# Attention with a routed feed-forward layer: query stacks zeroed in place, their transfers on two queues, early steps placed anew

## The chip, the cores and the metric

The kernel runs on one core of one Trainium2 chip. The time is the device time of the whole kernel in microseconds (us), the median of the runs; lower is better. TensorE does the matmuls (PE in the profile), VectorE (DVE) and ScalarE (ACT) evacuate PSUM, GpSimd (POOL) works on SBUF alone, SyncE (SP) only issues DMAs. ScalarE's and SP's queues issue the DMAs that matter here.

## What is computed

The input is x of 8 batches, 512 positions, 128 features. The output is x plus attention plus a routed feed-forward layer, both on the layer norm of x without scale or shift:

```python
xn = (x - mean(x)) / sqrt(var(x) + 1e-5)
q, k, v = split(xn @ qkv_w.T + qkv_b)          # 16 heads of 8 features
q, k = apply_rope(q), apply_rope(k)
attn = softmax(where(causal, -inf, q @ k.T / sqrt(8)))
a = (attn @ v) @ out_w.T + out_b
g = softmax(xn @ gate_w)                        # 8 experts, the two best per token
y_e = gelu(xn @ w1[e] + b1[e]) @ w2[e] + b2[e]
out = x + a + sum over the two best e of share_e * y_e
```

## The kernel before

**Groups and periods.** Four heads are a group, four groups a batch, 32 groups in all. The attention of one group is a period, of six pairs of chunks of scores. In a period, TensorE computes for group g the transposed scores into the banks `st` (line L1238), which ScalarE exponentiates into `probs` (L757) and TensorE multiplies with v (L1294). In the same pairs TensorE computes the untransposed scores of the group two periods on, into the two slots `wk` (L1250), and VectorE reduces them to row maxima `nm` (L900 to L911). The two slots alternate, so pair p waits for the reduction of pair p - 2. The `st` banks are a ring of three, whose order is written out in `RING_PRO` and `ring_of`; the order of the `wk` slots is in `PRO` and `slots_of`.

**Stacks.** The scores matmuls have 32 rows per head. The 8 features of a head stand there as a high and a low half, in three combinations, so that the products have more precision than one fp32r matmul. Row kind 3 of the query stack holds the negated row maxima (high and low half, in two of its eight rows) and zeros in the rest; in the key stack it holds ones, set once on POOL (L561). A batch's q and k are rotated (`rope_qk`), then split into `halves` (`split_qk`: a cast, L884, and a subtraction, L886, on VectorE; from batch 2 on `split_high` on ScalarE and `split_low` on VectorE). `put_pieces` (L416) copies `halves` into the stack of a group: three pieces of 128 KB for q and k, and one of 64 KB of zeros into row kind 3 of q. The semaphore `stacked[i]` counts 16 per piece; the split of the next batch waits until all four stacks have their pieces, since `halves` exists once. `stacks` exist twice, for even and odd batches.

**Maxima.** `max_rows` takes the maxima of a group, which TensorE turned into 16 rows beside pair 1 of the next period, splits them, and adds one to `mrow_done`. `put_mrows` on SP stores them to `m_dram` (L440), waits, and loads them into the query stack (L447), which the group's transposed scores need.

**Before the first period.** The x of each batch is loaded by SP. VectorE computes the statistics (`measure`: L847, L850, L852), POOL the inverse root (`root`: L539), VectorE normalises batches 0 to 3 (L858) and POOL batches 4 to 7 (L581). TensorE runs `keep_busy` fillers that nothing reads, turns xn (L1345), and projects q, k and v of batches 0 and 1. Batch 0 is rotated and split on VectorE. SP then issues pieces 0 and 1 of the four stacks, ScalarE pieces 2 and 3 and after them the evacuations of batches 2 and 3. Sixteen fillers, then `first_scores(0)` and `first_scores(1)` with their reductions. Between the two, VectorE runs `measure(6)` and `measure(7)`; the maxima of group 0 are turned beside pair 1 of group 1, so VectorE must first reduce that pair (`first_reduced`). POOL rotates batch 1 between normalising batches 5 and 6.

**Beside the first periods.** Period 0: batches 4 to 7 are turned (pairs 1, 2, 4, 5) and batch 1 split (pairs 3 and 5). Period 1: gate and logits. Periods 1 to 5: `route_beside` finds the two experts of each token, the places and the counts in small VectorE steps; POOL's `find_places` follows in period 4, and from period 5 on POOL scatters the rows to `xg_dram`. Before that, `xg_dram` must be cleared: ScalarE issues twelve clears of 384 KB from the tile `blank`, four each at the head of its exponentials in periods 0, 1 and 2 (L718). The experts run between periods 15 and 16. SP's list for a period is `put_mrows(period + 1)`, then the outputs and stacks due.

## Time and profile before

| | us |
|---|---|
| median of 3 runs | 579.27 |
| the three runs | 583.04, 579.27, 579.06 |
| the profiled execution, its time | 583.36 |
| its span, first to last instruction | 581.5 |
| TensorE busy | 504.3 (87%) |
| VectorE busy | 392.4 (67%) |
| ScalarE busy | 338.0 (58%) |
| POOL busy | 224.0 (39%) |
| mean granted clock of TensorE | 0.949 |

The profile is of one execution on the chip. Busy time is the time in which an engine had an instruction running; matmuls overlap, so a busy TensorE is not one at its peak. The granted clock is in parts of 2.4 GHz: 1.0 is 2.4 GHz and 0.5 is 1.2 GHz. A row of the timeline merges equal instructions that follow each other (x8); idle time before it stands in brackets, with what ended it, and a name with q (ACTq, SPq, DVEq) is an engine's queue, that is its sequencer.

### The profile page before, as it was taken

Reading aid. Unit: us, or ns where it says so; the run is one execution under the profiler, and the core shown is the slowest. Engines: PE = TensorE matmul, PEld = TensorE weight load, DVE = VectorE, ACT = ScalarE, POOL = GpSimd, SP = SyncE. Lnnn points to the kernel's source line nnn. Section 1 sums busy time; section 2 is a strip of 40 time slices with the busy share of each in tenths; the row PEclk is TensorE's granted clock in tenths of the full one; section 3 lists DMA queues with packets and bytes.
Section 4 is the critical chain, followed back from the end, with each engine's and each line's share of the span. In section 5 each row is a group of like instructions: output and inputs, shape, how many; then the busy total and the mean of one; then the engine's idle time right before and its main releaser. Section 6 shows DMA issues by size and latency. Waiting matters only on the chain.

```text
span 581.5 us, 13653 instructions
## 1 busy us (share of the span) xinstructions
PE 504.3 (87%) x4565; PEld 321.5 (55%) x4565; DVE 392.4 (67%) x827; ACT 338.0 (58%) x846; POOL 224.0 (39%) x238
## 2 busy tenths in 40 slices
PE   6867778888888888879999999999978988888886
PEld 4623333334444443459999999996444344444443
DVE  5956655787766767655666656665778778878843
ACT  1301654456666666656666666666765675665673
POOL 4499520058878878300000000000671583343350
PEclk8955995899999999989999999999999999999999
DMA  8270461220363154432222222220312423311121
GB/s 225 45 191 4 122 179 52 65 67 32 102 171 100 62 151 135 167 80 63 67 68 66 65 63 68 67 63 26 87 44 80 104 55 92 111 51 44 27 64 42
DMA packets 57844, 48.96 MB, mean 84 GB/s; under 512 B 8128, under 2 KB 47168, under 8 KB 57664
## 3 DMA queue, kind: packets, MB, share of 16 engines
q1 hardware_dynamic: 42768, 33.20, 20.7%
q0 software_dynamic: 4096, 8.40, 5.1%
q10 hardware_dynamic: 10928, 6.68, 4.1%
q8 instruction: 31, 0.51, 0.4%
q14 instruction: 21, 0.17, 0.1%
HBM read 17.38 MB, written 16.19 MB: 58 GB/s over the span
## 4 chain that ended last, share of the span: by engine, by line
PE 63%; DVE 20%; ACT 5%; issue 5%; SPq 2%; DMA 2%; ACTq 1%; DVEq 1%; POOL 1%; POOLq 0%
PE po L1294 12%; PE st L1238 11%; PE st L1459 11%; PE st L1259 7%; PE wk L1468 5%; PE st L1468 5%; PE wk L1276 4%; DVE nm L900 4%; ACT probs L757 4%; DVE nm L911 4%; DVE nm L905 3%; SPq L416 2%; DVE nm L907 2%; PE wk L1263 2%; PE st L1314 2%
## 5 line engine op out<-in xcount | busy, mean ns | idle before, releaser
L757 ACT ACTIVATE probs<-st 128x384 f32<-128x384 f32 (+1 forms) x384 | 181.0, 523 | 135.7 <-PE st L1259 124.1
L911 DVE TENSOR_REDUCE nm<-wk 128x2 f32<-128x1024 f32 (+2 forms) x129 | 122.6, 953 | 27.5 <-PE wk L1276 26.3
L1238 PE MATMUL st<-stack 32*128 32x512 f32 (+3 forms) x512 | 94.4, 403 | 51.1 <-DVEq L909 21.0
L1238 PEld LDWEIGHTS st<-stack 32*128 32x128 f32 x512 | 45.6, 188 | 139.9 <-ACT probs L757 89.4
L808 ACT ACTIVATE scratch<-st,scratch 128x128 f32<-128x128 f32 x284 | 80.9, 368 | 50.2 <-PE st L1459 50.2
L1250 PE MATMUL wk<-stack 32*128 32x512 f32 (+3 forms) x512 | 94.2, 406 | 8.2 <-ACTq L678 4.2
L572 POOL TENSOR_TENSOR scratch<-scratch,rope_sb 128x512 f32<-128x512 f32 x14 | 17.9, 1276 | 196.1 <-ACT scratch L671 190.3
L1294 PE MATMUL po<-probs,v_sb 128*9 128x512 f32 (+3 forms) x1024 | 88.9, 443 | 0.0
L637 POOL DMA_INDIRECT late<-y_dram,place x64 | 60.7, 949 | 67.7 <-DVE acc L1161 54.7
L1459 PE MATMUL st<-scratch 128*128 128x128 f32 x568 | 80.1, 285 | 4.3 <-ACT scratch L801 3.1
L1459 PEld LDWEIGHTS st<-scratch 128*128 128x128 f32 x568 | 70.6, 195 | 8.1 <-issue 3.5
L630 POOL DMA_INDIRECT xg_dram<-xn_room,place x64 | 62.4, 976 | 18.9 <-issue 18.9
L900 DVE TENSOR_REDUCE nm<-wk 128x2 f32<-128x512 f32 x64 | 44.3, 692 | 35.4 <-PE wk L1276 32.6
L1276 PE MATMUL wk<-maskb,identb 128*128 128x128 bf16 (+1 forms) x384 | 63.3, 249 | 0.0
L1259 PE MATMUL st<-maskt,identb 128*128 128x128 bf16 (+1 forms) x384 | 63.1, 247 | 0.0
L1250 PEld LDWEIGHTS wk<-stack 32*128 32x128 f32 x512 | 45.5, 195 | 11.8 <-DVE nm L911 5.5
L1112 DVE COPY scratch<-xn_room 128x516 f32 x71 | 30.4, 429 | 29.3 <-issue 27.9
L905 DVE TENSOR_REDUCE nm<-wk 128x2 f32<-128x768 f32 x31 | 29.7, 957 | 27.4 <-PE wk L1276 27.4
L1259 PEld LDWEIGHTS st<-maskt,identb 128*128 128x128 bf16 x384 | 22.0, 98 | 36.7 <-issue 29.4
L1116 DVE COPY late<-w_sb 128x640 f32 x71 | 35.0, 494 | 10.0 <-DVE attn L940 0.3
L1468 PE MATMUL st<-late,scratch 128*128 128x128 f32 x288 | 39.0, 280 | 0.4 <-issue 0.4
L1276 PEld LDWEIGHTS wk<-maskb,identb 128*128 128x128 bf16 x384 | 31.3, 100 | 12.0 <-issue 9.7
(136 smaller groups left out, 660.5 us busy)
## 6 DMA issues: line engine op xcount, KB each, us to landing
stack<-halves SPq DMA_DIRECT2D x92, 128.0 KB
xg_dram<-late ACTq DMA_DIRECT2D x12, 384.0 KB, 4.3
late<-xg_dram SPq DMA_DIRECT2D x71, 64.0 KB, 1.8
y_dram<-scratch SPq DMA_DIRECT2D x71, 64.0 KB, 1.6
xn_room<-in_w_dram SPq DMA_DIRECT2D x1, 2064.0 KB, 7.8
acc<-in_x_dram SPq DMA_DIRECT2D x8, 256.0 KB, 5.3
w_sb<-in_w_dram SPq DMA_DIRECT2D x8, 256.0 KB
stack<-zeros SPq DMA_DIRECT2D x28, 64.0 KB
```

Source lines behind the costliest of these rows:

```text
L630: nc.gpsimd.indirect_dma_start(xg_dram[:, :], bass.IndirectOffsetOnAxis(place[:, c, t:t + 1], 0), xn[:, t, :], None).then_inc(tokens_scatt ...
L757: nc.scalar.activation(probs[i % 2][:, 2 * gp + h, at:at + w], st[:, n % ST_BANKS, 0:w], ACT.Exp, scale=SCALE).then_inc(st_free, 1)
L808: last = nc.scalar.activation(h[k.p][:, c, :], h_ps[k.p][:, c * P:c * P + P], ACT.Gelu, bias=w1_e[k.p][:, F + c:F + c + 1])
L900: nc.vector.tensor_reduce(nm[i % 2][:, 1, g], both, AX.XY, ALU.max, negate=True).then_inc(second_tiles, 1)
L911: nc.vector.tensor_reduce(dst, src, AX.X, ALU.max, negate=True).then_inc(wk_free[w], 1)
L1238: last = nc.tensor.matmul(st[:, (n + h) % ST_BANKS, col:col + width], k[r, i_k, kt * P:kt * P + P], q[r, i_k, kt * P:S], start=piece == 0, ...
L1250: nc.tensor.matmul(out, q[r, i_q, j * P:j * P + P], k[r, i_q, 0:width], start=piece == 0, stop=False, skip_group_check=True)
L1259: nc.tensor.matmul(diag, identb[:, :], mask, start=False, stop=True, skip_group_check=True).then_inc(st_full, 1)
L1276: last = nc.tensor.matmul(diag, identb[:, :], mask, start=False, stop=True, skip_group_check=True)
L1294: last = nc.tensor.matmul(po[32 * g:32 * g + HD + 1, kt * P:S], v_sb[b.n % 2][:, kt, 4 * i + g, :], probs[i % 2][:, g, o:o + w], start=kt ...
L1459: last = nc.tensor.matmul(h_ps[k.p][:, c * P:c * P + P], w1_e[k.p][:, c * P:c * P + P], xgT[k.p][:, :], start=True, stop=True)
L1468: last = nc.tensor.matmul(y_ps[k.p][:, 0:D], h[k.p][:, c, :], w2_e[k.p][:, c * D:c * D + D], start=c == 0, stop=c == FC - 1)
```

## The change

- **Zeros.** VectorE sets both query stacks to zero at its very start (`q_zeroed`). For batches 0 and 1 the zero piece is left out, so a stack has three pieces; `landed` gives the counts that the waits need. From batch 2 on there are four, as before.
- **Two queues.** For batch 0 SP issues all three pieces of stack 0 and pieces 0 and 1 of the others; ScalarE issues piece 2 of stacks 1 to 3, behind the evacuations of batches 2 and 3.
- **POOL.** The key stacks are set to ones ahead of `root(0)`, `root(1)` follows `root(0)` ahead of the masks, and batch 1 is rotated ahead of normalising batch 4.
- **First maxima.** Group 0's maxima are turned into a bank of the `st` ring (`turn_first`, ring entry `ROW`), behind pair 0 of group 1, and split by `first_rows` before group 1's reductions. The ring is one entry longer, and the two `y_ps` banks of the experts change places.
- **Statistics.** `measure(6)` and `measure(7)` go behind pairs 2 and 4 of group 1.
- **Batch 1.** It is split at pairs 0 and 2 of period 0. Its stacks 0 and 1 are issued in period 0, 2 and 3 in period 1 (before: 0 in period 0, the rest in period 1).
- **Batch 2.** Its cast to the high half moves from ScalarE to VectorE (`split_qk` at pair 2 of periods 2 and 3).
- **Clears.** They move from ScalarE's queue to SP's: eight in period 2, two in each of periods 3 and 4.
- **Fillers.** `keep_busy(24)` ahead of the first turn of x becomes `keep_busy(44)`.

```diff
 CLEAR = 6
-PIECES = 4 * 16
+CLEARS = {2: range(8), 3: range(8, 10), 4: range(10, 12)}
+PIECES = (3 * 16, 4 * 16)
 ADD_AT = (2, 3, 4, 5)
...
     return sum(GATHERS[:late_by]) + GATHERS[late_by] * sum(p < pair for p in ADD_AT) // len(ADD_AT)
...
+def landed(batches):
...
+    return PIECES[0] * min(batches, 2) + PIECES[1] * max(batches - 2, 0)
...
-RING_PRO = [("QK"[k], h, b) for b in range(2) for k in range(2) for h in range(2)]
+RING_PRO = [("QK"[k], h, b) for b in range(2) for k in range(2) for h in range(2)] + ["ROW"]
 RING_START = [len(RING_PRO)]
...
         first = slot(("S", 0, 0), Batch(EXPERTS_AT))[0]
-        h_ps, y_ps, xT_ps = [st[:, k] for k in range(2)], [st[:, 2], wk[:, 1 - first, 0]], [po, wk[:, 1 - first, 1]]
+        h_ps, y_ps, xT_ps = [st[:, k] for k in range(2)], [wk[:, 1 - first, 0], st[:, 2]], [po, wk[:, 1 - first, 1]]
...
         zeros_set = sem("zeros_set")
+        q_zeroed = sem("q_zeroed")
         first_reduced = sem("first_reduced")
...
-                wait(sp, stacked[i], b.at(PIECES * b.n, PIECES))
-                put_pieces(sp, b.n, i, range(4))
+                wait(sp, stacked[i], landed(b.n))
+                put_pieces(sp, b.n, i, range(3 if b.n < 2 else 4))
...
-                sp.wait_ge(stacked[i], PIECES * (n + 1))
+                sp.wait_ge(stacked[i], landed(n + 1))
                 for r in range(2):
...
             sp.wait_ge(ones_set, 2)
+            sp.wait_ge(q_zeroed, 2)
             sp.wait_ge(split, 2)
-            for i in range(NI):
+            put_pieces(sp, 0, 0, range(3))
+            for i in range(1, NI):
                 put_pieces(sp, 0, i, (0, 1))
             put_mrows(0)
...
+            def clear(k):
+                sp.dma_start(xg_dram[k * P:(k + CLEAR) * P, :].rearrange("(k p) d -> p k d", p=P),
+                             blank[:, :, :]).then_inc(slots_cleared, 16)
...
                         store_out(OUT_AT[period])
-                    if period == 0:
-                        stack(Batch(1), 0)
-                    if period == 1:
-                        for k in range(1, NI):
-                            stack(Batch(1), k)
+                    if period < 2:
+                        stack(Batch(1), 2 * period)
+                        stack(Batch(1), 2 * period + 1)
                     if i == 0 and 0 < b.n and b.n + 1 < NB:
...
                         stack(b.plus(2), 1)
+                    if period in CLEARS:
+                        sp.wait_ge(blank_set, 1)
+                        for k in CLEARS[period]:
+                            clear(CLEAR * k)
                     if W2_AT <= period < W2_AT + E:
...
+            for t in stack_k:
+                nc.gpsimd.memset(t.bitcast(F32), 1.0).then_inc(ones_set, 1)
             root(0)
+            root(1)
             nc.gpsimd.memset(maskb[:, :, :], 0.0).then_inc(pool_consts_set, 1)
...
             nc.gpsimd.tensor_copy(identb[:, :], ident[:, :]).then_inc(pool_consts_set, 1)
-            root(1)
             nc.gpsimd.memset(blank[:, :, :], 0.0).then_inc(blank_set, 1)
...
             root(2)
-            for t in stack_k:
-                nc.gpsimd.memset(t.bitcast(F32), 1.0).then_inc(ones_set, 1)
             root(3)
...
+            rope_qk(Batch(1), 0)
+            rope_qk(Batch(1), 1)
             for b in range(POOL_NORM, NB):
-                if b == POOL_NORM + 2:
-                    rope_qk(Batch(1), 0)
-                    rope_qk(Batch(1), 1)
                 root(b)
...
             evac_qk(Batch(1), 1, "pro")
-            act.wait_ge(zeros_set, 1)
-            act.wait_ge(ones_set, 2)
-            act.wait_ge(split, 2)
-            for i in range(NI):
-                put_pieces(nc.scalar, 0, i, (2, 3))
             for b in range(2, POOL_NORM):
                 evac_xt(b)
-
-            def clear(k):
-                nc.scalar.dma_start(xg_dram[k * P:(k + CLEAR) * P, :].rearrange("(k p) d -> p k d", p=P),
-                                    blank[:, :, :]).then_inc(slots_cleared, 16)
+            act.wait_ge(ones_set, 2)
+            act.wait_ge(q_zeroed, 2)
+            act.wait_ge(split, 2)
+            for i in range(1, NI):
+                put_pieces(nc.scalar, 0, i, (2,))
...
                 for p in range(NI):
-                    wait(act, stacked[p], b.at(PIECES * b.n, PIECES))
+                    wait(act, stacked[p], landed(b.n))
                 nc.scalar.activation(high[k], qk[:, k], ACT.Copy).then_inc(high_ready, 1)
...
                 for i in range(NI):
-                    if b.n == 0 and i < 3:
-                        act.wait_ge(blank_set, 1)
-                        for k in range(4 * i, 4 * i + 4):
-                            clear(CLEAR * k)
                     if b.n == 1 and i == 0:
...
                         evac_qk(b.plus(2), i, halves=(0,))
-                    if i in (2, 3) and most:
+                    if i in (2, 3) and most and b.n > 0:
                         split_high(b.plus(2), i - 2)
...
         def _(dve):
+            for t in stack_q:
+                nc.vector.memset(t.bitcast(F32), 0.0).then_inc(q_zeroed, 1)
             nc.vector.memset(po[:, :], 0.0).then_inc(v_ones_set, 1)
...
                 for p in range(NI):
-                    wait(dve, stacked[p], b.at(PIECES * b.n, PIECES))
+                    wait(dve, stacked[p], landed(b.n))
                 nc.vector.tensor_copy(high[k], qk[:, k]).then_inc(high_ready, 1)
...
                                         ALU.add).then_inc(acc_done, 1)
...
+            def first_rows():
...
+                n = ring("ROW", None, "pro")
+                dve.wait_ge(st_full, n + 1)
+                src = st[0:G * TJ, n % ST_BANKS, 0:P]
+                nc.vector.tensor_copy(mrow[0][:, 0, :], src).then_inc(mrow_high_ready, 1)
+                dve.wait_ge(mrow_high_ready, 1)
+                nc.vector.tensor_tensor(mrow[0][:, 1, :], src, mrow[0][:, 0, :].bitcast(F32),
+                                        ALU.subtract).then_inc(st_free, 1)
+                dve.wait_ge(st_free, n + 1)
+                dve.sem_inc(mrow_done, 1)
...
                 maxima(0, None, 0, pair, "pro")
-            measure(6)
-            measure(7)
+            first_rows()
             for pair in range(PAIRS):
-                maxima(1, None, 1, pair, "pro", pair == 1)
-                if pair == 1:
-                    dve.wait_ge(first_reduced, 1)
-                    max_rows(0, ("S", 1, 1), None, "pro")
+                maxima(1, None, 1, pair, "pro")
+                if pair in (2, 4):
+                    measure(5 + pair // 2)
...
                         if pair == 1 and more:
-                            dve.wait_ge(first_reduced, period + 2)
+                            dve.wait_ge(first_reduced, period + 1)
                         if pair == 1 and period + 1 < GROUPS:
                             max_rows(period + 1, ("S", i, 1), b)
-                        if period == 0 and pair in (3, 5):
-                            split_qk(b1, pair // 4)
+                        if period == 0 and pair in (0, 2):
+                            split_qk(b1, pair // 2)
                         if pair == 2 and i in (2, 3) and b.n + 2 < NB:
-                            split_low(b.plus(2), i - 2)
+                            (split_low if b.n > 0 else split_qk)(b.plus(2), i - 2)
                         if pair == 3 and i == 3 and b.n > 0:
...
             pe.wait_ge(ident_ready, 1)
-            keep_busy(24)
+            keep_busy(44)
             turn_x(0)
...
             def wait_stack(g):
-                pe.wait_ge(stacked[g % NI], PIECES * (g // NI + 1))
+                pe.wait_ge(stacked[g % NI], landed(g // NI + 1))
...
+            def turn_first():
...
+                n = ring("ROW", None, "pro")
+                pe.wait_ge(st_free, n + 1 - ST_BANKS)
+                pe.wait_ge(nm_done, 1)
+                nc.tensor.matmul(st[0:G * TJ, n % ST_BANKS, 0:P], nm[0][:, :, :].rearrange("p j g -> p (j g)"),
+                                 ident[:, :], start=True, stop=True).then_inc(st_full, 1)
+                pe.wait_ge(st_full, n + 1)
+                pe.sem_inc(maxima_turned, 1)
...
                 for pair in range(PAIRS):
-                    scores(g, None, g, pair, "pro", g - 1 if pair == 1 and g > 0 else None)
+                    scores(g, None, g, pair, "pro")
+                    if g == 1 and pair == 0:
+                        turn_first()
```

## Rows read from the trace of the kernel before

**Rows 1.** The page, TensorE's granted clock in 40 slices.

```profile
PEclk8955995899999999989999999999999999999999
```

**Rows 2.** Timeline 8 to 24 us; start, duration, engine, line; idle time before.

```profile
8.40 1.27 DVE L858 TENSOR_SCALAR xn_room<-acc,mv,rstd 128x128 f32<-128x128 f32 x4
...
11.21 1.76 DVE L858 TENSOR_SCALAR xn_room<-acc,mv,rstd 128x128 f32<-128x128 f32 x4 [1.54 <-POOL rstd L539]
...
15.40 3.56 POOL L561 MEMSET stack<- 128x2048 f32 x2
...
15.59 3.40 DVE L852 TENSOR_SCALAR rstd<-mv 128x4 f32<-128x4 f32 x1
...
19.07 0.69 DVE L871 TENSOR_TENSOR scratch<-scratch 128x512 f32<-128x512 f32 x1
...
20.86 0.68 DVE L868 TENSOR_TENSOR scratch<-scratch,rope_sb 128x512 f32<-128x512 f32 x1
...
23.37 0.69 DVE L886 TENSOR_TENSOR halves<-scratch,halves 128x512 fp32r<-128x512 f32 x1
```

**Rows 3.** Timeline 24 to 33 us.

```profile
24.16 7.23 SPq L416 DMA_DIRECT2D stack<-halves  x8
...
26.66 1.91 PE L1351 MATMUL wk<-ident 128*128 128x128 f32 x16
...
32.01 1.31 ACT L676 ACTIVATE xnT<-wk 128x512 f32<-128x512 f32 x2 [7.83 <-issue]
...
32.80 0.80 PE L1250 MATMUL wk<-stack 32*128 32x512 f32 x2 [4.22 <-ACTq L678]
```

**Rows 4.** Timeline 41 to 52 us.

```profile
41.25 0.87 DVE L847 BATCH_NORM_STATS2 stats<-acc 128x6 f32<-128x128 f32 x4
...
46.78 0.35 SPq L440 DMA_DIRECT2D m_dram<-mrow  x1
...
51.05 0.80 PE L1238 MATMUL st<-stack 32*128 32x512 f32 x2 [0.52 <-DMA stack<-m_dram]
```

**Rows 5.** Timeline of PE, 80 to 114 us.

```profile
80.30 0.50 PE L1238 MATMUL st<-stack 32*128 32x512 f32 x2 [0.46 <-ACT probs L757]
...
84.13 0.44 PE L1238 MATMUL st<-stack 32*128 32x384 f32 x2 [2.02 <-ACT probs L757]
...
91.78 0.79 PE L1238 MATMUL st<-stack 32*128 32x512 f32 x2 [1.38 <-ACT probs L757]
...
99.14 0.80 PE L1238 MATMUL st<-stack 32*128 32x512 f32 x2 [0.48 <-DVEq L909]
...
102.24 0.65 PE L1238 MATMUL st<-stack 32*128 32x384 f32 x2
...
113.55 0.50 PE L1238 MATMUL st<-stack 32*128 32x512 f32 x2
```

**Rows 6.** Timeline of PE, start and end of period 6.

```profile
138.68 0.49 PE L1238 MATMUL st<-stack 32*128 32x512 f32 x2 [0.81 <-DVEq L909]
...
150.81 0.49 PE L1238 MATMUL st<-stack 32*128 32x512 f32 x2 [0.83 <-DVEq L909]
```

**Rows 7.** The chain that ended last; start, us, what.

```profile
88.19 2.43 DMA stack<-zeros
```

**Rows 8.** Timeline 0 to 12 us.

```profile
0.92 0.48 DVE L839 MEMSET po<- 128x512 f32 x1 [0.77 <-PEq L1537]
...
1.56 5.38 PE L1351 MATMUL wk<-ident 128*128 128x128 f32 x24 [1.56 <-POOL ident L533]
...
5.62 0.87 DVE L847 BATCH_NORM_STATS2 stats<-acc 128x6 f32<-128x128 f32 x4 [3.93 <-DMA acc<-in_x_dram]
...
9.73 0.66 PE L1345 MATMUL wk<-ident,xn_room 128*128 128x128 f32 x4 [2.78 <-DVE xn_room L858]
```

**Rows 9.** Windows; stretch, length, granted clock, DMA share, GB/s.

```profile
68.00:69.00 1.00, 1.00 1.15 347
```

**Rows 10.** The page, DMA issues; count, KB each, us to landing.

```profile
xg_dram<-late ACTq DMA_DIRECT2D x12, 384.0 KB, 4.3
```

## The prediction, made before the changed kernel ran

> **What bounds the kernel now.** I began with the forty slices of the page, 14.5 us each [rows 1]. The granted clock is 0.8 to 1.0 nearly everywhere; it is 0.5 in slices 3 and 4 (29 to 58 us) and in slice 7 (87 to 102). The experts, and the periods from number 5 on, keep their instructions under the change, so I read the first 120 us alone: the timeline, beside the chain of waits. Four things are to be seen there.
>
> First, the front of VectorE's list [rows 2]. Normalising batch 1 starts at 11.21, after 1.54 us of idle time ended by `root(1)` of POOL, and takes 1.76 us against 1.27 for batch 0. At 15.40 POOL starts the two memsets of `stack_k` (3.56 us). A four-column add of VectorE that starts at 15.59 then takes 3.40 us and everything behind it is held; the first rope reaches its sum at 19.07, though its products cost 0.68 each (20.86). Batch 0's split ends at 24.06 (23.37 + 0.69).
>
> Second, the road from that split to the first scores [rows 3]. SP issues eight transfers in 7.23 us. ScalarE issues eight more and only then evacuates batches 2 and 3, at 32.01; the first scores matmul waits 4.22 us for ScalarE's queue and starts at 32.80, 8.74 us after the split.
>
> Third, the row maxima of group 0 [rows 4]. They leave for the stack at 46.78 and TensorE waits for them at 51.05, where period 0 begins. Before that VectorE does the statistics of batches 6 and 7 (from 41.25, 2.8 us), and splits the rows only after two pairs of group 1.
>
> Fourth, the periods [rows 5]. I take a period from the first `L1238` matmul of its first pair to the next one's. Periods 0 and 1 together last 80.30 - 51.05 = 29.25 us, period 2 18.84, period 3 14.41. Period 6, the same place in the next batch as period 2, lasts 12.13 [rows 6]. Period 2 has two holes: TensorE waits 2.02 us at 84.13 for exponentials that stand behind four clears on ScalarE, and 1.38 us at 91.78, because ScalarE's `split_high` waited for the last `stack<-zeros` of batch 1, issued at 88.19 and 2.43 us on its way [rows 7]. Slice 7 of the clock lies behind these holes.
>
> **Part 1, to the split of batch 0.** `root(1)` moves ahead of the masks: 1.54 us of idle goes, and the 1.76 - 1.27 = 0.49 that normalising lost beside POOL's memsets. With `stack_k` set at the start, the sum of rope comes 0.1 + 2 x 0.68 = 1.46 after the add began, where it took 19.07 - 15.59 = 3.48: 2.0 less. Together 4.0. I give back 0.4 because the memsets of `blank` and `zeros` now fall beside batch 2's small add: 3.6 (bounds 2.5 and 4.0), so the split ends near 20.45.
>
> Two things must hold [rows 8]. The memsets of `stack_q` lie on VectorE ahead of the first statistics, which start when x lands, at 5.62. The trace has no such memset; the nearest row is 0.48 us for 512 columns, so 4 x 0.48 = 1.9 each, 3.9 for both from 0.92 on, and 0.8 for the three small ones behind them: 5.6, no cost. The bounds are nothing and 0.6 us, if the rate is a sixth worse than that row; a gain is excluded, since nothing starts before x lands. The other is `keep_busy(44)`. The 24 fillers took 5.38 us, 0.224 each; sixteen later ones take 1.91, 0.119 each [rows 3]. So the first ran at 1.2 GHz. The turn of x at 9.73 took 0.165 for each of its four, so the clock rose in between. If the other twenty fillers run at 2.4 GHz they end at 6.94 + 2.4 = 9.3, ahead of the turn, and cost nothing; if at 1.2 GHz, at 11.4, 1.7 us late. I take the first. What they buy is that the projections of batch 0 find the clock up; without it ScalarE's evacuation would hold the earlier rope, and some 1.3 of the 3.6 would be lost.
>
> The same held add bears on the memsets. The Trainium skill (SBUF — State Buffer, "Who interferes with whom") says that VectorE and GpSimd share a pair of ports which the first comer holds for its whole instruction, and that a VectorE instruction with at most one SBUF input outside the two-port modes does not contend. The held add at 15.59 agrees with the first; by the second the two engines' memsets at the start run side by side, and no row here shows that. If they excluded each other, it would be rival (b).
>
> **Part 2, split to the first scores.** ScalarE's evacuations now precede its transfers. TensorE is ready when normalising 2 and 3, their turns and sixteen fillers are through: 26.66 + 1.91 = 28.57 in the trace, less 3.6, is 24.97. Stack 0 has three pieces, first on SP: 3 x 0.90 (7.23 / 8) and the landing of 2.43 give 20.45 + 5.1 = 25.6, less where the other queue is silent. I take 25.3: 7.5 us gained here (bounds 7.2 and 7.8). The zero pieces are hidden or gone; ScalarE's three transfers and SP's other six have until 33, for group 1.
>
> **Part 3, to period 0.** VectorE was through with group 0 41.25 - 32.80 = 8.45 us after the first scores: now 33.75. Turning the rows costs some 0.7 and splitting them 0.6, so `put_mrows(0)` starts at 35.0 and not at 46.78, and the rows are in 4.27 later, as before, at 39.3. That wait is gone; late next is VectorE, which owes group 1 six reductions (8.45 less the first pair's 1.2; with TensorE a pair ahead, 6.9) and, now among them, two `measure`s of 1.4 (0.87 and two short steps). The bank for period 0's first pair is free after five reductions and one `measure`: 35.0 + 5.3 + 1.4 = 41.7, 9.3 gained; the second pair waits for the last reduction at 44.7, where I take 8 gained. In period 0 batch 1's two splits move from pairs 3 and 5 to pairs 0 and 2, the same work, beside TensorE's projections and turns of x. I carry 8.7 (8.0 to 9.3) to the start of period 1. POOL does batch 1's rope first, then normalises 4 to 7, held by the late statistics, and is done near 48; the last turn of x is due at 53.
>
> **Part 4, periods 1 to 4.** In period 1 ScalarE is rid of four clears, but the gate's sixteen 512-column matmuls keep TensorE in pair 0 either way: nothing (up to 1.8). In period 2 both holes go, and the fall of the clock with them. I put it at period 6's 12.13 plus 1.0 for the routing steps and for the cast of 0.43 that moves from ScalarE to VectorE: 13.1, so 5.7 gained (bounds 3.4, the two holes alone, and 6.7). Period 3's first pair took 102.24 - 99.14 = 3.10 in slice 7's clock; half of it would be 1.55, less a second cast, and I take 0.9 (0 to 1.4). Stacks 2 and 3 of batch 1 are issued in period 1, behind `put_mrows(2)`, and landed near 72 on the new clock; the cast that waits for them, with all of VectorE's list and so TensorE's banks behind it, comes at about 76.
>
> The clears are now on SP, eight of them behind `put_mrows(3)` and ahead of `put_mrows(4)`. Eight are 3.1 MB; at the 347 GB/s of a window with four in flight [rows 9] that is 9 us, and about 12 lie between the two. `put_mrows(4)` has some 8 us until period 4 and took 4.3, so 3 to 4 more are covered. The last two clears precede the first scatter, which POOL's own rope holds back longer: nothing.
>
> **Sum.** 8.7 + 0 + 5.7 + 0.9 = 15.3 us off the profiled execution's own 583.36: 568.1. That execution is 4.1 above the median of 579.27; with the same difference off the median, 564.0. About 3 us of the sum is clock in periods 2 and 3, which the faster executions may never have lost.
>
> **Rivals.**
> (a) The transfers bind, not their issue. Twelve pieces are 1.5 MB, 4.5 us at 347 GB/s; if all share, stack 0 lands that and 2.43 and a first issue of 0.9 after the split, at 28.3: 3 us later, 567. Against it: its three are first in the queue. Chance 0.12. The Trainium skill (DMA: Bandwidth & Descriptors, "Issuing engines are not separate DMA queues") says that issuing on several engines saves only the sequencer's time; by that rule the second queue buys nothing and this case is what is left.
> (b) The start is held: the two engines' memsets exclude each other (four of 1.8 us from 0.9 on, and the small ones: statistics 3.3 late), or the fillers end at 11.4, 1.7 late. 565.7 to 567.3. Chance 0.20.
> (c) The clock stays up. TensorE no longer idles from 28.6 to 32.8; if it keeps 2.4 GHz through the first scores and period 0, the stretch of slices 3 and 4 yields 3 us more: 561. Against it: slice 4 stayed at 0.5 though the second group's scores and half of period 0 ran in it. Chance 0.12.
> (d) The clears hold SP. If SP is blocked until each has landed (4.3 us [rows 10]), eight take 34 us, `put_mrows(4)` is 23 late and period 4 waits 19: 583, slower than before. It decides from about 3.7 us per clear; SP's stack issues took 0.90. Chance 0.03.
> (e) Something takes the head start back: period 2 keeps its holes behind the transfers, now on VectorE, or VectorE with its extra casts is the bound throughout: 570 to 576. Chance 0.06.
> The forecast itself, 561.5 to 566, has 0.47.
>
> **The numbers.** A difference under about 1% (5.8 us) can hardly be told from none in this kernel. The range 558.5 to 571 takes in the forecast, (a), (b), (c) and the bounds of periods 2 and 3. Faster by over 1%: 0.93; within: 0.04; slower: 0.03.
>
> **What would show it.** Statistics at 5.6; the `stack_k` memsets over by 5.3; the split's end near 20.5; first scores near 25 with no wait on ScalarE's queue; `put_mrows(0)` near 35; period 0 at 42, period 1 near 58, period 2 of about 13 us at a clock of 1.00, period 4 near 98, and the same lengths as before from there. Wrong would be: statistics at 8 or 9, a wait on `stack<-halves` ahead of the first scores, `m_dram` landing late in period 3, or a gain that is there at period 4 and gone at the end.

## The result, and the profile after

The changed kernel takes 577.2 us (median of 16, 573.6 to 578.6) against 579.37 (median of 16, 577.75 to 583.45) for the kernel before on the same chip: a ratio of 0.9938 [0.9917, 0.9959], 2 us faster where I had forecast 15. Its profiled execution took 577.0 us (span 575.2, mean granted clock 0.967) against 583.36 (581.5, 0.949).

First the granted clock in the slices of the page, which answers to [rows 1]:

```profile
PEclk9965799999999999989999999999999999999999
```

The low stretch of the third and fourth slice is still there and reaches into the fifth (0.6, 0.5, 0.7). The seventh is at 0.9 where it was at 0.5.

**The start** (timeline, 0 to 12 us; start, us, engine, line, operation, idle time before and its releaser), which answers to [rows 8]:

```profile
1.23 1.76 DVE L845 MEMSET stack<- 128x2048 f32 x1 [1.08 <-PEq L1566]
1.46 3.54 POOL L557 MEMSET stack<- 128x2048 f32 x2
...
1.56 7.37 PE L1368 MATMUL wk<-ident 128*128 128x128 f32 x44 [1.56 <-POOL ident L547]
...
3.37 1.76 DVE L845 MEMSET stack<- 128x2048 f32 x1 [0.38 <-issue]
...
5.85 0.24 DVE L854 BATCH_NORM_STATS2 stats<-acc 128x6 f32<-128x128 f32 x1
...
11.18 3.67 PE L1331 MATMUL st<-xnT,w_sb 128*128 128x512 f32 x8 [0.78 <-ACT xnT L689]
```

The memsets of the two engines run side by side, 1.76 us each on VectorE and 3.54 us for the two on POOL; statistics begin 0.23 us later than before; the fillers are over at 8.93, and the projections of batch 0 find the clock up.

**From the split on** (timeline, 19 to 34 us), which answers to [rows 2, 3]:

```profile
19.60 0.69 DVE L893 TENSOR_TENSOR halves<-scratch,halves 128x512 fp32r<-128x512 f32 x1
...
20.21 8.23 DVE L865 TENSOR_SCALAR xn_room<-acc,mv,rstd 128x128 f32<-128x128 f32 x8
...
20.47 1.27 POOL L586 TENSOR_TENSOR scratch<-scratch,rope_sb 128x512 f32<-128x512 f32 x1 [4.93 <-DVE halves L893]
...
21.70 1.26 POOL L587 TENSOR_TENSOR scratch<-scratch,rope_sb 128x512 f32<-128x512 f32 x1
...
26.84 1.26 POOL L589 TENSOR_TENSOR scratch<-scratch 128x512 f32<-128x512 f32 x1
...
28.49 1.12 PE L1362 MATMUL wk<-ident,xn_room 128*128 128x128 f32 x4 [3.39 <-DVE xn_room L865]
...
29.40 3.62 PE L1368 MATMUL wk<-ident 128*128 128x128 f32 x16
...
32.95 0.79 PE L1267 MATMUL wk<-stack 32*128 32x512 f32 x2
```

The split ends at 20.29, as forecast. Then VectorE's eight normalising instructions for batches 2 and 3 take 8.23 us, where they took 2.13 before, beside the six instructions of batch 1's rope on POOL (20.47 to 28.1; three of them are shown). TensorE waits 3.39 us for the last of them, its granted clock falls to 0.50, the sixteen fillers take 3.62 us where they took 1.91, and the first scores start at 32.95, where they started before.

**Period 0** (timeline, 48 to 72 us):

```profile
49.38 0.79 PE L1255 MATMUL st<-stack 32*128 32x512 f32 x2
...
56.10 10.49 POOL L608 TENSOR_TENSOR acc<-acc,ob_sb 128x512 f32<-128x512 f32 x8
...
58.75 1.36 DVE L891 CAST halves<-scratch 128x512 fp32r<-128x512 f32 x1
...
60.14 1.64 DVE L893 TENSOR_TENSOR halves<-scratch,halves 128x512 fp32r<-128x512 f32 x1
...
63.07 0.63 PE L1362 MATMUL wk<-ident,xn_room 128*128 128x128 f32 x4 [1.47 <-DVE nm L918]
...
66.62 0.79 PE L1255 MATMUL st<-stack 32*128 32x512 f32 x2 [0.41 <-DVEq L916]
...
69.55 2.75 PE L1423 MATMUL wk<-xnT,gw_sb 128*32 128x512 f32 x16
```

The second half of batch 1's split takes 3.0 us, where the same two instructions took 1.1 at 19.14 and 19.60. POOL is adding the output bias to x meanwhile. Period 1 then opens at the low clock, and the gate's sixteen matmuls take 2.75 us, where they took 1.90 before.

**The periods**, from the first 512-column `st<-stack` matmul of each to that of the next, as in [rows 5, 6], in us. The last five rows are from the experiments below.

| profiled execution | period 0 starts | 0 | 1 | 2 | 3 | 4 | 5 | 6 | 7 | own time |
|---|---|---|---|---|---|---|---|---|---|---|
| before | 51.05 | 15.44 | 13.81 | 18.84 | 14.41 | 13.05 | 12.08 | 12.13 | 11.40 | 583.36 |
| after | 49.38 | 17.24 | 16.41 | 12.58 | 12.79 | 13.06 | 12.08 | 12.13 | 11.39 | 577.00 |
| before, 2nd (e9) | 50.90 | 16.41 | 15.38 | 16.40 | 12.33 | 13.08 | 12.09 | 12.13 | 11.39 | 579.97 |
| before, 3rd (e10) | 52.17 | 15.60 | 13.80 | 16.10 | 12.32 | 13.06 | 12.07 | 14.65 | 11.40 | 582.19 |
| after, 2nd (e11) | 50.06 | 17.38 | 16.18 | 12.57 | 12.79 | 13.07 | 12.09 | 12.13 | 11.39 | 577.55 |
| rope late (e2) | 41.68 | 16.33 | 14.15 | 12.58 | 13.32 | 13.06 | 12.08 | 12.12 | 11.40 | 567.87 |
| rope late, 2nd (e12) | 41.68 | 16.39 | 14.16 | 12.58 | 12.80 | 13.07 | 12.09 | 12.11 | 11.40 | 566.42 |

Read along the first two rows. Of the 15.3 us forecast for the start of period 4, 113.55 - 108.40 = 5.15 are there. The start of period 0 gives 1.67 instead of 9.35, periods 0 and 1 take 4.40 longer instead of 0.65, and periods 2 and 3 give 7.88 instead of 6.6. The sum of the three differences, 7.68, 3.75 and -1.28, is the 10.15 us that are missing.

### The profile page after: what moved, and what is told of

Its sections match the earlier page's. It is cut to its first block, busy times and chain, and to the rows that moved or that the text cites. A ratio compares the mean times of both kernels' runs of the same rounds, so it can differ in the third digit from the quotient of the medians.

```text
span 575.2 us, 13688 instructions
## 1 busy us (share of the span) xinstructions
PE 500.7 (87%) x4585; PEld 321.3 (56%) x4585; DVE 401.9 (70%) x831; ACT 337.5 (59%) x844; POOL 225.0 (39%) x238
## 3 DMA queue, kind: packets, MB, share of 16 engines
HBM read 17.38 MB, written 16.19 MB: 58 GB/s over the span
## 4 chain that ended last, share of the span: by engine, by line
PE 65%; DVE 23%; ACT 5%; issue 5%; DVEq 1%; ACTq 0%
PE po L1311 12%; PE st L1255 12%; PE st L1488 11%; PE st L1276 7%; PE st L1497 5%; PE wk L1497 5%; DVE nm L918 5%; PE wk L1293 4%; DVE nm L907 4%; ACT probs L766 4%; DVE nm L912 3%; PE st L1331 2%; DVE nm L914 2%; PE wk L1280 2%; DVE xn_room L865 2%
## 5 line engine op out<-in xcount | busy, mean ns | idle before, releaser
L1255 PE MATMUL st<-stack 32*128 32x512 f32 (+3 forms) x512 | 92.9, 396 | 48.5 <-DVEq L916 20.9
L1267 PE MATMUL wk<-stack 32*128 32x512 f32 (+3 forms) x512 | 92.0, 396 | 3.9 <-DVE nm L918 3.4
L1311 PE MATMUL po<-probs,v_sb 128*9 128x512 f32 (+3 forms) x1024 | 87.6, 438 | 0.0
L1293 PE MATMUL wk<-maskb,identb 128*128 128x128 bf16 (+1 forms) x384 | 62.1, 245 | 0.0
L1267 PEld LDWEIGHTS wk<-stack 32*128 32x128 f32 x512 | 44.3, 189 | 7.2 <-DVE nm L918 5.8
L1497 PE MATMUL wk<-late,scratch 128*128 128x128 f32 x288 | 38.8, 278 | 0.4 <-issue 0.4
```

The lines of the kernel that those rows point to most:

```text
L1255: last = nc.tensor.matmul(st[:, (n + h) % ST_BANKS, col:col + width], k[r, i_k, kt * P:kt * P + P], q[r, i_k, kt * P:S], start=piece == 0, ...
L1267: nc.tensor.matmul(out, q[r, i_q, j * P:j * P + P], k[r, i_q, 0:width], start=piece == 0, stop=False, skip_group_check=True)
L1293: last = nc.tensor.matmul(diag, identb[:, :], mask, start=False, stop=True, skip_group_check=True)
L1311: last = nc.tensor.matmul(po[32 * g:32 * g + HD + 1, kt * P:S], v_sb[b.n % 2][:, kt, 4 * i + g, :], probs[i % 2][:, g, o:o + w], start=kt ...
L1497: last = nc.tensor.matmul(y_ps[k.p][:, 0:D], h[k.p][:, c, :], w2_e[k.p][:, c * D:c * D + D], start=c == 0, stop=c == FC - 1)
```

## The experiments

All times are compared with those of the kernel before on the same chip: e1 to e4 ran on one chip, e5 to e8 on a second, e9 to e12 on a third. The ratios, with their 95% intervals, are estimated from the single runs and are not the quotients of the medians.

**The hold of the normalising.** Theory 1: VectorE's `tensor_scalar` from SBUF and POOL's instructions can't run together, and batch 1's rope, which used to come behind POOL's fifth normalising, now meets VectorE's. e1 makes the rope wait for that normalising; e2 puts the rope back where it was in POOL's list; e4 gives the kernel before the early rope and nothing else.

e1, in POOL's list:

```diff
+            pool.wait_ge(xn_ready, TJ * POOL_NORM)
             rope_qk(Batch(1), 0)
             rope_qk(Batch(1), 1)
```

> The changed kernel, with one wait added on POOL: batch 1's rope starts only once VectorE has normalised batch 3. Theory 1 (POOL's rope, now early, holds VectorE's eight normalising instructions: 8.2 us where they took 2.1): they take 2.1 to 2.6 us again, the first scores start at 26 to 27 instead of 33, period 0 about 6 earlier, and the median is 570 to 572. Theory 2 (the transfers of stack 0 or the statistics bind anyway): the normalising is short but the first scores still start after 28.5, and the median stays above 573. Theory 3 (whatever is won ahead of period 0 is lost again in periods 0 and 1, which wait for POOL): period 0 starts 6 earlier, but period 2 less than 3 earlier; median 574 or more.

e2 and e12, the same kernel:

```diff
-            rope_qk(Batch(1), 0)
-            rope_qk(Batch(1), 1)
             for b in range(POOL_NORM, NB):
                 root(b)
+                if b == POOL_NORM + 2:
+                    rope_qk(Batch(1), 0)
+                    rope_qk(Batch(1), 1)
                 normalise(b)
```

> The changed kernel with batch 1's rope back between POOL's normalising of batches 5 and 6, as before the change. Theory 1: VectorE's normalising takes 2.1 to 2.3 us and the first scores start at 25 to 26, as predicted; but the split of batch 1 in period 0 then waits for a rope that ends near 36 to 44, which period 0 (start near 42) can still hide. Median 569 to 573. Theory 2: first scores after 28.5, median above 573. If the rope's early place is worth something of its own, this one is slower than the run with the wait by the wait for the rope in period 0.

e4, on the kernel before:

```diff
+            rope_qk(Batch(1), 0)
+            rope_qk(Batch(1), 1)
             for b in range(POOL_NORM, NB):
                 root(b)
-                if b == POOL_NORM + 2:
-                    rope_qk(Batch(1), 0)
-                    rope_qk(Batch(1), 1)
                 normalise(b)
```

> The kernel before, with one part of the change alone: batch 1's rope ahead of POOL's normalising of batch 4. Theory 1: VectorE's normalising of batches 2 and 3, which starts at 24.0 as the rope does, takes 8 us instead of 2.1 and ends at 32; the turns, the evacuations and the fillers follow, so the first scores start at about 35.5 instead of 32.8 and the median is 1.5 to 3 us above that of before, 581 to 583. Theory 2 (the engines' ports have no part in it): the normalising takes 2.1 us, the first scores stay at 32.8 behind ScalarE's transfers, and the time is that of before within 0.5.

| | median us (range, n) | ratio | before there |
|---|---|---|---|
| e1 | 572.01 (569.5 to 577.7, 4) | 0.983 [0.973, 0.993] | 582.46 (13) |
| e2 | 569.73 (567.9 to 576.9, 4) | 0.983 [0.974, 0.992] | 582.46 |
| e4 | 581.43 (580.0 to 587.1, 10) | 1.001 [0.997, 1.005] | 582.46 |

The timeline of e2, 19 to 30 us:

```profile
20.20 2.13 DVE L866 TENSOR_SCALAR xn_room<-acc,mv,rstd 128x128 f32<-128x128 f32 x8
...
23.36 1.91 PE L1369 MATMUL wk<-ident 128*128 128x128 f32 x16
...
25.20 0.50 PE L1268 MATMUL wk<-stack 32*128 32x512 f32 x2
```

And of e4, 22 to 35 us:

```profile
23.66 8.21 DVE L857 TENSOR_SCALAR xn_room<-acc,mv,rstd 128x128 f32<-128x128 f32 x8
...
23.92 1.26 POOL L572 TENSOR_TENSOR scratch<-scratch,rope_sb 128x512 f32<-128x512 f32 x1 [3.62 <-ACT scratch L670]
```

Without the early rope the same eight instructions take 2.13 us, the fillers run at 2.4 GHz, the first scores start at 25.20 at full clock, the rows of group 0 leave at 33.98 and period 0 starts at 41.68. With it, in a kernel that shares nothing else of the change, they take 8.21, and the first scores come at 35.93 instead of 32.80. Theory 1 is shown both ways. e1 took 2.14 us for them, its first scores started at 26.91 and its period 0 at 42.79, 6.6 us earlier than in after. It was 1.1 us behind e2 by then (the eight begin at 21.33 and not at 20.20): its statistics began at the same time, 5.86, but batch 0's projections took 5.37 us instead of 3.67, at a mean granted clock of 0.68 from 11.1 to 16.5. In e4 period 0 starts at 53.28, 2.23 us later than in before. I had expected 1.5 to 3 us of that in the median; it isn't seen, though the interval, up to 1.005, doesn't exclude it.

**The hold of the split.** Theory: POOL's additions of the output bias hold VectorE's cast and subtraction of period 0. e3 (on e1) and e5 (on e2) let them wait for batch 1's split; e8 is e5 with the split at pairs 3 and 5, where it stood before the change.

```diff
             pool.wait_ge(ob_ready, 1)
+            pool.wait_ge(split, 4)
             for b in range(NB):
```

> The first run's wait and a second one on POOL: its eight bias adds start only when batch 1 is split. Theory 1, second place (the bias adds held the two halves of batch 1's split in period 0, 3.0 us for 1.1, and after that hole the clock fell, with 16.4 us for period 1 against 13.8): cast and subtraction at pair 2 of period 0 take 0.43 and 0.69, the clock stays at 1.00 from there on, periods 0 and 1 together take 29 to 30 us instead of 33.7, and the median is 3 to 4 us below the first run's: 566 to 569. Rival (periods 0 and 1 are long for the projections, turns and the gate at a clock that is low for other reasons): they keep 32 to 34 us, and the median is that of the first run.

> The changed kernel with batch 1's rope back behind POOL's normalising of batch 5, and POOL's bias adds only once batch 1 is split. If both holds of VectorE by POOL are real and additive: first scores at 25.2, period 0 at 41.7, cast and subtraction at pair 2 of period 0 take 0.43 and 0.69, periods 0 and 1 together 29.8 (30.5 with the bias adds early), and with the clock at 1.00 from period 1 on period 4 starts near 97. Median 567 to 570, about 10 to 12 below before. If the bias adds, now later, hold something else (the rope of batch 2 in period 1, on POOL behind them), periods 1 and 2 grow and the median is that of the run with the late rope alone or above.

e8, in VectorE's list:

```diff
-                        if period == 0 and pair in (0, 2):
-                            split_qk(b1, pair // 2)
+                        if period == 0 and pair in (3, 5):
+                            split_qk(b1, pair // 4)
```

> The run with late rope and late bias adds, with batch 1 split at pairs 3 and 5 of period 0 as before the change. The prediction counted the move as nothing: periods 0 and 1 together 29.8 within 0.5 and the same median within 0.7. Rival: the splits at pairs 0 and 2 stand where VectorE is behind (statistics of batch 7, the first reductions) and cost what the later ones would not: periods 0 and 1 are 0.5 to 1.5 us shorter here; or batch 1's stacks, issued later, reach period 2 late and it grows.

The timelines of e2 (the first three rows) and of e5:

```profile
49.11 10.49 POOL L609 TENSOR_TENSOR acc<-acc,ob_sb 128x512 f32<-128x512 f32 x8
...
50.99 0.90 DVE L892 CAST halves<-scratch 128x512 fp32r<-128x512 f32 x1
...
51.92 1.64 DVE L894 TENSOR_TENSOR halves<-scratch,halves 128x512 fp32r<-128x512 f32 x1
```

```profile
50.20 0.42 DVE L893 CAST halves<-scratch 128x512 fp32r<-128x512 f32 x1
...
50.66 0.69 DVE L895 TENSOR_TENSOR halves<-scratch,halves 128x512 fp32r<-128x512 f32 x1
...
51.49 4.94 POOL L610 TENSOR_TENSOR acc<-acc,ob_sb 128x512 f32<-128x512 f32 x4 [2.33 <-issue]
```

| | periods 0 + 1 | 2 | 3 | 6 | median us (range, n) | ratio |
|---|---|---|---|---|---|---|
| e2 | 30.48 | 12.58 | 13.32 | 12.12 | 569.73 | 0.983 [0.974, 0.992] |
| e3 | 29.83 | 12.57 | 15.46 | 14.64 | 572.53 (569.4 to 573.8, 4) | 0.983 [0.975, 0.990] |
| e5 | 28.96 | 12.58 | 14.00 | 14.64 | 573.1 (569.3 to 574.1, 6) | 0.986 [0.983, 0.989] |
| e8 | 30.25 | 14.16 | 14.00 | 12.13 | 570.29 (568.4 to 571.8, 4) | 0.983 [0.980, 0.986] |

The kernel before took 582.46 us beside e2 and e3 and 580.4 (n 11) beside e5 and e8.

The hold is real, 2.54 us against 1.11 for the pair of instructions. What it costs periods 0 and 1 differs: freeing the pair shortens them by 1.5 us in e5 against e2, and not at all in e3 against e1, where they last 29.83 and 29.79 (in e1 the pair took 2.49 us). I had expected 3 to 4 us less in e3's median; it is 572.53 beside e1's 572.01. Nor is e5's ratio below e2's. Against e2, e5's profiled execution gave back 3.2 us in periods 3 and 6: the second half of period 3 was at 0.66 of the clock (0.76 in e2), and the first 2.6 us of period 6 at 0.53 (1.00 in e2). e8 is the control for the place of the split: in its one trace, periods 0 and 1 are 1.3 us longer than e5's and period 2 1.6. The 1.3 us speak for the new place when nothing holds it. The 1.6 don't show it: the clock stood at 0.71 from 76 to 80 us there, and e1, with the split at pairs 0 and 2, has 14.00 us in period 2 too, also with a low clock. The medians show no gain of the new place.

**The clears, and the fillers.** Both are edits of e5. e6 puts the clears back on ScalarE in batch 0's periods; e7 has 24 fillers at the start instead of 44.

```diff
-                    if period in CLEARS:
-                        sp.wait_ge(blank_set, 1)
-                        for k in CLEARS[period]:
-                            clear(CLEAR * k)
...
+                    if b.n == 0 and i < 3:
+                        act.wait_ge(blank_set, 1)
+                        for k in range(4 * i, 4 * i + 4):
+                            clear(CLEAR * k)
```

> The run with late rope and late bias adds, its twelve clears moved back to ScalarE's queue, four each at the head of periods 0, 1 and 2. The prediction's part 4 (the clears at the head of period 2 are one of the two holes there): period 2 takes 14.5 to 16 us instead of 12.6, 2 to 4 us more at the median, and the clock may fall behind the hole. Rival (the only hole that mattered in period 2 was ScalarE's wait for the last zeros of batch 1, which is gone either way): period 2 stays at 12.6 to 13, and the median within 1 us.

```diff
-            keep_busy(44)
+            keep_busy(24)
```

> The run with late rope and late bias adds, with 24 fillers ahead of the first turn of x instead of 44. The prediction's part 1: the granted clock falls at about 10.5 as before the change, the eight projection matmuls of batch 0 take 5.1 us instead of 3.7, the first rope finds its second evacuation 1.3 us late, and the split of batch 0 ends at 21.5 instead of 20.3; everything behind is 1.2 us later, a median 1 to 1.5 us above. Rival (the twenty more fillers are hidden and buy nothing): the split ends at 20.3 and the median is the same within 0.7.

e6 took 569.22 us (567.6 to 574.6, n 4), 0.984 [0.979, 0.988]; its period 2 lasts 13.62 where e5's lasts 12.58 (I had expected 14.5 to 16), and e5's clock fall in period 6 is missing (12.13). In this pair of traces the clears on SP are worth 1.0 us of period 2, and this can't be seen in the medians. e7 took 573.8 (572.3 to 575.6, n 4), 0.989 [0.985, 0.992]. Its rows of the start:

```profile
11.18 5.16 PE L1333 MATMUL st<-xnT,w_sb 128*128 128x512 f32 x8 [0.78 <-ACT xnT L691]
...
15.45 0.69 DVE L877 TENSOR_TENSOR scratch<-scratch,rope_sb 128x512 f32<-128x512 f32 x1 [1.63 <-ACT scratch L686]
...
21.09 0.69 DVE L895 TENSOR_TENSOR halves<-scratch,halves 128x512 fp32r<-128x512 f32 x1
```

The projections take 5.16 us instead of 3.67, rope waits 1.63 us for them, the split ends at 21.78 instead of 20.29 and period 0 starts at 43.16 instead of 41.70: 1.5 us, which I had put at 1.3. The medians, 573.8 and 573.1, don't show it. All five traces with 24 fillers have projections of 5.07 to 5.91 us. Of the nine with 44, eight have 3.67, and e1 has 5.37: the longer row of fillers nearly always kept the clock up, but not always.

**The same kernels again.** The forecast's third term came from one execution that took 4 us more than the median. e9 and e10 are the kernel before, e11 the one after and e12 is e2, unchanged, one execution each. A further run of the kernel before took 579.5 us on this chip.

> The kernel before, unchanged, profiled a second time. Asked: is the 18.84 us of period 2 that the forecast's third term came from the kernel's own, or that of one slow execution (583.36 us, against a median of 579.27)? Theory 1 (own): period 2 takes 18 to 19 us again, with the same waits for the stack, and any difference in total lies in other periods. Theory 2 (that execution's): period 2 takes 15 to 17 us in an execution near the median, and the third term, 5.7 us, was read 2 to 4 us too large. Periods 0, 1 and 5: 15.4, 13.8 and 12.1 us under both.

> The same again, a third profiled execution of the kernel before. Theory 1: period 2 at 18 to 19 us in each. Theory 2: period 2 at 15 to 17 us wherever the execution's time is near 579 us; in either case the difference between two executions of this kernel is one or two periods with TensorE's granted clock at 0.50 in one and 1.00 in the other, some 1.5 to 2.6 us each.

> The kernel after, unchanged, profiled again. Theory 1: the two holds stand in every execution: normalising of 8 tiles takes 8.2 us, first scores at 32.9, periods 0 and 1 together 33 to 34 us. Theory 2: they are one execution's accident, and normalising takes under 3 us here. Both: periods 3 to 6 differ from the first execution by whole falls of the clock, 1.5 to 2.6 us each, if by anything.

> The kernel after with batch 1's rope behind POOL's fifth normalising, profiled again (first time: 567.87 us, the fastest of its executions; median 569.73). Theory 1: first period at 41.7 and periods 0 to 2 at 16.3, 14.2, 12.6 us again, so that what an execution nearer the median takes more lies in periods 3 to 6, with the clock at 0.50 in one of them. Theory 2: the start itself varies, and the first period comes 1 to 2 us later.

Their periods are in the table above. Windows over periods 2 (in three stretches) and 3, of the first execution and then of the second (e9); columns are the stretch, its length, busy time of PE, PEld, DVE, ACT and POOL, the granted clock, and DMA:

```profile
80.30:84.13 3.83, 1.81 (x16) 0.54 (x16) 2.65 (x5) 0.77 (x3) 0.03 (x1) 1.00 1.01 271
84.13:91.78 7.65, 5.77 (x38) 2.91 (x38) 3.36 (x7) 2.96 (x7) 0.00 (x0) 0.60 0.76 212
91.78:99.14 7.36, 6.51 (x48) 3.55 (x49) 4.55 (x9) 3.76 (x8) 0.00 (x0) 0.50 0.01 3
99.14:113.55 14.41, 12.59 (x99) 5.89 (x100) 10.87 (x22) 6.79 (x15) 0.00 (x0) 0.76 0.23 55
```

```profile
82.69:87.11 4.42, 1.81 (x16) 0.54 (x16) 2.66 (x5) 0.78 (x3) 0.04 (x1) 1.00 0.99 258
87.11:93.53 6.42, 6.33 (x38) 3.42 (x38) 3.16 (x7) 3.30 (x7) 0.00 (x0) 0.56 0.68 207
93.53:99.09 5.56, 4.34 (x53) 2.46 (x50) 4.66 (x9) 3.43 (x7) 0.00 (x0) 0.90 0.03 7
99.09:111.42 12.33, 9.85 (x99) 4.76 (x100) 10.78 (x22) 6.91 (x15) 0.00 (x0) 1.00 0.23 55
```

The instructions are the same and VectorE's busy time too. In the first execution the clock, once down, stays at 0.50 through the rest of period 2 and into period 3; in the second it is back at 1.00 within period 2, and periods 2 and 3 together last 28.73 us instead of 33.25 (28.42 in the third). So 4.5 to 4.8 us of what I read as the kernel's belonged to one execution. Periods 0 and 1 vary too: 29.25 and 29.40 us in two executions of before, 31.79 in e9, where I had expected no difference. The after kernel repeats itself, holds included: 8 normalising instructions of 0.33 to 1.42 us from 20.2 on, periods 0 and 1 together 33.56.

e12 is the fastest execution of all, 566.42 us, with no clock fall from period 2 to 7. Its periods 2 and 3:

```profile
72.23:84.81 12.58, 9.68 (x102) 5.02 (x103) 10.90 (x21) 6.98 (x15) 0.03 (x1) 1.00 0.42 125
84.81:97.61 12.80, 9.84 (x100) 4.77 (x100) 11.22 (x23) 6.49 (x14) 0.00 (x0) 1.00 0.66 184
```

## Why the prediction was wrong

**The failed steps.** Part 2 said that TensorE is ready "when normalising 2 and 3, their turns and sixteen fillers are through: 26.66 + 1.91 = 28.57 in the trace, less 3.6". That supposes that the normalising keeps its length; it took 6.1 us more (8.23 less 2.13), and the fillers behind it 1.7 more at the low clock. Together they make up the 7.75 us between 25.20 in e2 and 32.95 in after to 0.1. I had written in Part 3 that "POOL does batch 1's rope first", and had asked of it only whether POOL itself would be ready in time, never what it runs beside. The row that warned me was already mine: the 0.49 us that normalising loses beside POOL's memsets in [rows 2], and the add held for 3.40 us there. The Trainium skill (SBUF — State Buffer, "Who interferes with whom") names `tensor_scalar` and `cast` among the operations that can take the shared ports, says that a `tensor_tensor` with both inputs in SBUF contends with GpSimd's reads, and that the later comer is blocked for a whole instruction. The traces agree: 8 x 128 columns in 8.21 to 8.23 us, about one normalising for each 1.27 us instruction of POOL. I had weighed this section of the Trainium skill for the memsets alone.

Part 3 said that "batch 1's two splits move from pairs 3 and 5 to pairs 0 and 2, the same work". They are the same instructions, but the second half stands at a place where POOL's bias additions run. Periods 0 and 1 lasted 3.75 and 3.66 us longer than the forecast 29.9 in the two executions of after. The bias additions account for 1.5 of that at most (e2 against e5; nothing in e1 against e3). The larger part goes with the rope's place: with the rope late and the additions as in after, the two periods last 30.48 (e2) and 30.55 (e12). The rows show where the rest lies: from 65 to 70 us, across the start of period 1, the granted clock is 0.50 again in both executions of after, while in e2 and e12 it is 1.00 throughout period 1. Why the first hold should bring this second fall isn't shown; e9, a kernel without either hold, has it too. With both holds removed the two periods last 28.96 (e5) and 29.83 (e3), at or below the forecast.

**A mis-sized term.** Part 4's 6.6 us for periods 2 and 3 came out in the profiled pair (7.88), but against the other two executions of before the gain is 3.4 and 3.1 (28.73 and 28.42 less 25.37). I had written: "About 3 us of the sum is clock in periods 2 and 3, which the faster executions may never have lost." Still I subtracted the whole from the median. What the other two executions don't have is 3.2 to 3.5 of the 6.6. The same difference separates the profiled pair (6.36 us apart) from the medians (2.2): before's profiled execution lies 4.0 above its median, that of after 0.2 below its own. Of the 13.2 us between the forecast 564.0 and the measured 577.2, this makes up 4.3; the profiled execution alone was 8.9 off (577.0 for 568.1).

**What held.** Part 1: the split at 20.29 against 20.45, statistics at 5.85 (5.6), so the memsets cost 0.23 us at most, and the worth of the fillers. Part 2 and 3, once the rope is moved back: first scores 25.20 (25.3), period 0 at 41.68 (41.7). The first of these is in part luck: the 25.3 rested on the landing of stack 0, but the scores follow the fillers (23.36 + 1.91 = 25.27) without a wait. Period 2's 12.58 us (13.1), and period 4 on unchanged. With rope late the whole gain at the start of period 4 is 113.55 - 98.06 = 15.5 us against before's first execution, where I had summed 15.3; against the other two it is 13.4 and 11.9, so that agreement leans on the one slow execution.

**The rivals.** (a) Transfers did not bind: with nothing else late the first scores came at 25.20. SP's nine issues took 6.00 us there, 0.67 each where I had reckoned 0.90. (b) The memsets didn't exclude each other, and the fillers ended at 8.93. The Trainium skill (SBUF — State Buffer, "Who interferes with whom") has it that a VectorE instruction with at most one SBUF input, outside the two-port modes, does not contend with GpSimd, and the trace agrees for the memset, which has none. (c) The clock didn't stay up: in e2 the first scores begin at full clock, but the windows from 30.00 to 41.68 stand at 0.50, and in e12 that from 41.68 to 50.00 too. (d) SP's eight clears took 8.0 us at 90.31 and the next rows left at 100.29, unhindered. (e) had the nearest time (570 to 576, seen 577.2), by another mechanism: what took the head start back was first of all POOL, not the transfers or the extra casts.

**What stays open.** Why the clock falls in period 3 or 6 in one execution and not in another. In the kernel before, period 6 lasted 12.13 us twice and 14.65 once; in e3 and e5 14.64 each. An experiment that holds TensorE busier in these periods was not made, so I can't say that the 1.5 us saved by e5 were lost to the earlier schedule and not to chance. No run leaves out the zeros in place, the second queue or the early maxima by itself either, so what each gives of the 9.4 us at the start of period 0 isn't separated.

**The better version.** Moving two calls back (e2) takes 569.73 us and 0.983 [0.974, 0.992], clearly below before; its interval just touches the 0.9938 [0.9917, 0.9959] of after. e5, e6 and e8, which also free the split, are at 0.986 [0.983, 0.989], 0.984 [0.979, 0.988] and 0.983 [0.980, 0.986], all below that of after. The executions don't separate the four.

## What to carry to other kernels

When a step is moved on POOL or VectorE, list what the other engine runs at its new place, with the kind of each instruction. An instruction that was harmless where it stood can hold, at its new place, the one stretch that sets the start of everything. And before a gain is read from a hole in one trace, compare that execution with the median: where it is slower, look for the stretch with the low clock and take a second execution before its length enters the sum.

## What the runs showed of the hardware

- Beside the rope the hold is one-sided. POOL's rope took 1.26 to 1.28 us per instruction with VectorE's normalising beside it (after, e11) and without (e1); VectorE's eight took 8.2 us against 2.1.
- Beside the split it isn't quite. POOL's eight bias additions took 10.49 us with the split's second half among them (after, e2) and 9.88 where they waited for it (e5), so POOL lost 0.6 us and VectorE 1.4 (2.54 against 1.11 in e2 and e5).
- Granted clock and duration part at the very start. Two windows of after, over the 44 fillers:

```profile
1.60:4.00 2.40, 2.40 (x12) 2.40 (x13) 2.02 (x2) 0.00 (x0) 2.40 (x2) 1.00 0.84 213
...
6.90:8.90 2.00, 2.00 (x19) 1.79 (x17) 1.90 (x15) 0.00 (x0) 1.19 (x2) 1.00 1.02 309
```

  Both are recorded at 1.00, but a filler takes 0.20 us in the first and 0.105 in the second. Part 1 had taken the slow fillers of before for 1.2 GHz; its trace records 1.00 there as well.
- An idle gap of TensorE can cost more than its length. In after, 3.39 us of waiting were followed by fillers at half speed, 1.7 us more; in e7 twenty fillers fewer at the start went with projections 1.49 us longer.
- The same kernel can differ by 5 us and more between executions: the 16 runs of before span 5.7 us, those of after 5.0. In the traces compared here most of the difference lies in stretches at a granted clock of 0.50 that one execution has and another has not, or has for longer: 2.5 us in period 6, 4.5 in periods 2 and 3.

One window shows the last point, period 6 of e10 and then of e9 (first stretch of each):

```profile
135.12:137.50 2.38, 2.38 (x16) 0.76 (x16) 1.42 (x3) 1.09 (x2) 1.77 (x3) 0.50 0.15 53
```

```profile
136.59:139.00 2.41, 2.41 (x23) 0.91 (x24) 1.72 (x3) 1.10 (x3) 1.80 (x3) 1.00 0.16 54
```

TensorE is busy throughout in both. It gets through 16 matmuls in the one and 23 in the other.
